# Releasing a packed-weight buffer after its last read instead of after the whole dequantization step

### Which function is being tuned?

```python
msb = w >> 4
lsb = (w & 15 ^ 8) - 8
g = jnp.concatenate([msb, lsb], axis=1).reshape(-1, GROUP)   # GROUP = 64
deq = g.astype(s.dtype) * s[:, None]
...
xn = _layernorm(x)                                  # x: (4, 2048, 4096)
s = attention(xn, wq, wk, wv, wo)                   # 32 heads, window 1024
a = jnp.einsum('bsd,hd->bsh', xn, W1)               # W1, W3: 11008 x 4096
b = jnp.einsum('bsd,hd->bsh', xn, W3)
h = jax.nn.silu(a) * b
f = jnp.einsum('bsh,dh->bsd', h, W2)
out = x + s * jax.nn.silu(f)
```

### What was edited?

A new semaphore counts each second read of a packed buffer (L740). The load into that buffer two units later waits for this count, instead of the count of finished units. Everything else is as before; the scale loads still wait for the finished unit.

```diff
@@ semaphores of the stage
             sDQ1 = S()
             sDQ3 = S()
+            sRDa = S()
@@ SP queue, packed loads
                             if nraw >= 2:
-                                s.wait_ge(deq_sem_of(nraw - 2).h,
-                                          deq_done_count(nraw - 2))
+                                s.wait_ge(sRDa.h, nraw - 1)
                             s.dma_start(
                                 out=bint(RW13[sl], w),
@@ DVE, one unit
                                         in0=bint(RW13[nraw % 2], w),
                                         scalar1=15, scalar2=8,
                                         op0=ALU.bitwise_and,
-                                        op1=ALU.bitwise_xor)
+                                        op1=ALU.bitwise_xor) \
+                            .then_inc(sRDa.inc().h, 1)
                         v.drain()
                         v.tensor_tensor(out=b16(dst + (2 * u) * w, w),
                                         in0=bint(TMPH[tp], w),
```

### Where does the old version spend its time?

One profiled execution on the slowest core, in us unless ns is written; L12 is line 12 of the kernel. 1 busy time (PEld: TensorE's weight loads), 2 busy tenths in 40 slices (PEclk: granted clock), 3 DMA queues, 4 the chain that ended last, 5 costly groups with the idle time before them and its releaser, 6 DMA issues.

```text
span 12116.0 us, 82817 instructions; the slowest of 8 cores (11847.7 to 12116.0 us)
## 1 busy us (share of the span) xinstructions
PE 7147.0 (59%) x26048; PEld 2728.9 (23%) x26048; DVE 3576.3 (30%) x6188; ACT 1137.7 (9%) x1761; POOL 2211.4 (18%) x2836
## 2 busy tenths in 40 slices
PE   2557544447777777777766666667744435435345
PEld 1222111113333333333321111123311112112112
DVE  3110111114444444444434444420122222222222
ACT  4000000000000000000023333320000000000000
POOL 2000000013333333333300000000122222222222
PEclk9667666667888888888976666678877667767667
DMA  9222333335555555555410000013466656556656
GB/s 76 35 33 32 45 46 48 47 55 120 112 116 113 113 114 115 115 119 117 107 38 6 7 9 6 7 29 56 82 118 120 121 111 117 110 107 119 111 105 121
DMA packets 1264424, 962.65 MB, mean 79 GB/s; under 512 B 899504, under 2 KB 969136, under 8 KB 1263808
## 3 DMA queue, kind: packets, MB, share of 16 engines
q0 software_dynamic: 963472, 502.69, 26.2%
q1 hardware_dynamic: 291312, 437.90, 17.0%
q10 hardware_dynamic: 9216, 16.78, 0.4%
HBM read 989.95 MB, written 56.13 MB: 86 GB/s over the span
## 4 chain that ended last, share of the span: by engine, by line
DMA 43%; PE 33%; DVE 11%; issue 5%; ACT 4%; DVEq 3%; POOL 2%; ACTq 0%; SPq 0%; POOLq 0%
DMA BI<-pk 14%; DMA B<-hact_h 11%; PE ps L422 10%; DMA B<-s2b 9%; PE ps L801 6%; PE ps L1204 4%; DMA B<-wq 4%; PE ps L1024 4%; PE ps L981 2%; PE ps L985 2%; DVE B L746 2%; DVE B L918 2%; PE ps L969 2%; DVE ps L914 2%; DVE B L750 2%
## 5 line engine op out<-in xcount | busy, mean ns | idle before, releaser
L801 PE MATMUL ps<-B 128*128 128x512 bf16 x11008 | 2535.0, 396 | 914.2 <-DVE B L767 655.0
L1204 PE MATMUL ps<-B 128*128 128x512 bf16 x5504 | 1587.6, 456 | 1828.8 <-DMA B<-hact_h 1088.8
L801 PEld LDWEIGHTS ps<-B 128*128 128x128 bf16 x11008 | 1109.7, 101 | 2339.6 <-issue 1255.9
L422 PE MATMUL ps<-B 128*128 128x512 bf16 x4096 | 1248.5, 480 | 428.6 <-DMA B<-wq 294.8
L1204 PEld LDWEIGHTS ps<-B 128*128 128x128 bf16 x5504 | 603.6, 112 | 2812.8 <-issue 2450.7
L1151 DVE TENSOR_SCALAR BI<-BI 128x512 int32<-128x512 int32 x344 | 148.8, 433 | 3015.1 <-DMA B<-s2b 2976.1
L422 PEld LDWEIGHTS ps<-B 128*128 128x128 bf16 x4096 | 470.9, 117 | 1182.0 <-issue 1158.5
L736 DVE TENSOR_SCALAR BI<-BI 128x512 int32<-128x512 int32 (+1 forms) x704 | 324.1, 460 | 1208.2 <-DMA BI<-pk 1186.9
L491 DVE TENSOR_TENSOR B<-B 128x512 f32<-128x512 bf16 x96 | 66.5, 693 | 2004.2 <-DMA B<-B 2004.2
L914 DVE TENSOR_TENSOR ps<-ps,B 128x512 f32<-128x512 f32 x800 | 509.9, 694 | 411.5 <-PE ps L969 410.7
L969 PE MATMUL ps<-B 128*128 128x512 bf16 x800 | 447.7, 594 | 260.3 <-ACT B L943 254.8
(11 more groups left out here) (80 smaller groups left out, 5179.5 us busy)
## 6 DMA issues: line engine op xcount, KB each, us to landing
B<-hact_h SPq DMA_DIRECT2D x688, 256.0 KB, 13.2
BI<-pk SPq DMA_DIRECT2D x672, 256.0 KB, 5.2
BI<-pk POOLq DMA_DIRECT2D x344, 256.0 KB, 4.4
B<-s2b POOLq DMA_DIRECT2D x688, 128.0 KB, 9.9
B<-s1b POOLq DMA_DIRECT2D x672, 128.0 KB, 6.0
B<-s3b POOLq DMA_DIRECT2D x672, 128.0 KB, 6.0
B<-ctx POOLq DMA_DIRECT2D x128, 256.0 KB, 5.9
B<-wq POOLq DMA_DIRECT2D x32, 1024.0 KB, 13.8
```

The lines of the kernel that those rows point to most:

```text
L422: ins = t.matmul(ps[:, 0:512], b16(WCOL[sl] + td * 128, 128), b16(rhs_off(kind, td, tc), 512), start=(td == 0), stop=(td == DT - 1))
L801: ins = t.matmul(ps[:, 0:512], b16(dst + td * w + thl * 128, 128), b16(XNQ + td * 1024 + tc * 512, 512), start=(td == 0), stop=(td == DT - 1))
L1204: ins = t.matmul(PSX[m][:, 0:512], b16(HACT6[n % 4] + m * 128, 128), b16(W2T6[n % 20], 512), start=(t2 == 0), stop=(t2 == HT - 1))
```

### What were the times without the change?

| | before |
|---|---|
| time, median of 3 runs | 12072.37 us (11949.83 to 12113.46) |
| profiled execution | 12118.56 us, span of its slowest core 12116.0 us |
| spans of the 8 cores | 11847.7 to 12116.0 us |
| PE busy | 7147.0 us (59%) |
| DVE busy | 3576.3 us (30%) |
| POOL busy | 2211.4 us (18%) |
| gate/up stage, 2767 to 6144 us | 3377 us: PE busy 2534.84, DVE 1559.39, PE clock 0.85, DMA share 0.53 |

### Did it help?

Run time went down by 2.3%.

| | before | after |
|---|---|---|
| time, median | 12092.92 us (10 runs) | 11901.14 us (9 runs) |
| ratio of the undisturbed runs | 1 | 0.9766, 95% interval 0.9679 to 0.9852 |
| profiled execution, span of its slowest core | 12116.0 us | 11819.0 us (time 11820.93 us) |
| gate/up stage, first to last matmul, cores 0 to 5 | 3360 to 3405 us | 3131 to 3170 us |
| the same on cores 6 and 7 | 3484 and 3487 us | 3327 and 3340 us |

In some executions the cores of one die run at a lower granted clock and take some per cent longer; these disturbed runs are left out of the ratio but not of the medians. The ratio is worth 12092.92 x 0.0234 = 283 us, with 179 to 388 us by its interval. The interval holds values on both sides of 2%, so the runs do not decide whether the gain is over 2%.

A forecast was written before the change was run, and what follows sets the result against it. The prediction took DVE's dequantization, paced by the packed buffers' load cycle, to bound the gate/up stage. A gain of 12 us a block, 250 us over 21 blocks, gave 11820 us, range 11640 to 12000 us.

The forecast's parts named there:

- Both dequantizations lie on the path: Gate/up stage: both dequantizations of a block, about 60 us each, lie on the path that sets the end.
- 0.65 us a unit if nothing changed, 0.4 us kept: Packed buffer's cycle: 0.65 us a unit saved at unchanged landings, 437 us over 21 blocks; 0.4 us expected to remain.
- DMA engines that would be about 0.8 busy: Dequantization stretches: the same bytes in less time raise DMA share from 0.65 to 0.69 to about 0.8, lengthening landings.
- The end set by the busy PE, 55.2 us: Dequantization beside the busy PE: the gain ends at 55.2 us of matmuls, 256 x 52.87/245.
- 12 us a block: Gate/up stage: gain counted for both dequantizations of a column block, 250 us over 21 blocks.
- The way to a slower end, scale loads crowded out: Gate/up scale loads: 0.15 us more wait for each of 704 units gives about 12180 us; slower by over 2%, chance 0.04.

### Why was the prediction right?

The forecast was 11820 us, 2.3% less, with 11640 to 12000 us as its range. Measured were a median of 11901.14 us and a ratio of 0.9766, interval 0.9679 to 0.9852, also 2.3% less. That the two agree to a tenth of a per cent is luck, as the interval is 1.7% wide; what the mechanism accounts for is told below.

**The main cause.** In the gate/up stage each of two packed buffers goes round a cycle of load, two integer reads, two multiplications, and this cycle paces DVE, the engine that dequantizes, which paces PE. Releasing the buffer after the reads takes both multiplications out of it. The cycle, which covers two units of 128 x 512 packed values, went from 7.89 to 7.19 us on average. A dequantization of one matrix of a block, 16 units, went from 59.8 to 55.3 us where PE is half idle beside it (first matrix) and from 59.3 to 53.6 us where it is busy (second matrix), 10.2 us a block together. About 0.4 us of it was lost in the rest of the block, and the stage's mean over the eight cores went from 3408 us to 3195 us, which is 213 us less for 21 full blocks and a half one. (The unchanged kernel's stage took 3455 us in another execution at a lower granted clock, with dequantizations of 60.2 and 59.5 us.) PE's granted clock was higher after on cores 0 to 5, 0.89 instead of 0.85 to 0.87, but that is not the cause: the stretch that PE's chains set for the most part, between the two dequantizations, took 38.0 us before and 37.7 us after. With the release moved back by one multiplication a third of the shortening was left (57.9 us against 59.55 before and 54.45 after). With four buffers and the old release DVE's wait for packed tiles fell from 1181.2 to 87.2 us on core 0, and a dequantization took 49 us. So it is the time that a load has, however it is given, and neither the semaphore nor anything else in the edit. (Part of the wait moved to the scale loads in that run: all waits for loads went from 1190.5 to 788.7 us.)

**Both dequantizations lie on the path: right.** The prediction read this from PE's two waits, one for the finished matrix and one for the product step, which DVE reaches only after a dequantization. Both fell, from 259.2 to 166.8 us and from 655.0 to 591.7 us on core 0, and both stretches became shorter on every core.

**0.65 us a unit if nothing changed, 0.4 us kept: the right mechanism, a little too large.** The prediction took the two multiplications out of the cycle, 0.65 us for each unit, and gave back a part for longer landings. Kept were 5.1 / 16 = 0.32 us. The landings of packed loads lengthened from 5.2 to 6.0 us: of the 1.37 us from the end of the second integer read to the end of the second multiplication that were taken out of a cycle of two units, 0.8 us came back as landing time, and (1.37 - 0.8) / 2 = 0.29 us is close to what was kept. The prediction put it down to DMA engines that would be about 0.8 busy; their mean share in the dequantizations of core 0 went from 0.65 to 0.72. That sharing makes the landings long was shown directly: without the second scale load of each unit they took 4.6 us and a dequantization 45 us.

**The end set by the busy PE, 55.2 us: mis-sized, and it bit elsewhere.** The prediction took 55.2 us of matmuls as a floor for the dequantization beside them, and counted 12 us a block; its own terms, 6.4 us and 60 - 55.2 = 4.8 us, give 11.2. That dequantization came to 53.6 us on average, below the floor. The chains start at once after the products, and DVE starts later: on core 0 after at 4405.63 us, 4.75 us after the end of its last product. The SP queue issues the first load only behind the stores of the products, and this load then takes 4.01 us to land (L768 is the product, L736 the first read of a unit; the chain, then DVE's timeline: start us, us, what):

```profile
4400.19 0.69 DVE B L768
4401.45 4.01 DMA BI<-pk
```

```profile
4405.63 0.43 DVE L736 TENSOR_SCALAR BI<-BI 128x512 int32<-128x512 int32 x1 [4.75 <-DMA BI<-pk]
```

So the floor for the dequantization itself is lower by these microseconds. Where the clock is lower PE did set the end of many blocks: on cores 6 and 7 the granted clock from 2800 to 5500 us was 0.77, and 0.89 on the others after. On core 7 DVE's wait for PE before a new matrix rose from 37.2 to 150.3 us, and its stage gained 147 us, where those of cores 0 to 5 gained 217 to 249 us. The mean of the eight cores is 213 us, where the forecast had 250 us.

The window of 2800 to 5500 us after, on cores 0 and 7 (length, busy us of PE, PEld, DVE, ACT and POOL, clock, DMA share, GB/s), and core 7's wait for PE before, then its waits after, over its stage:

```profile
2800.00:5500.00 2700.00, 2088.04 (x9339) 927.26 (x9338) 1332.20 (x2482) 88.38 (x148) 953.27 (x1169) 0.89 0.59 123
...
2800.00:5500.00 2700.00, 2311.37 (x8726) 951.23 (x8723) 1237.03 (x2327) 81.21 (x136) 880.28 (x1096) 0.77 0.56 115
```

```profile
DVE BI L736 <- PE ps L801: 37.2, 14, 5.0
```

```profile
DVE BI L736 <- DMA BI<-pk: 902.2, 467, 6.5
DVE B L768 <- PE ps L802: 665.6, 88, 10.4
PE ps L802 <- DVE B L768: 476.2, 21, 32.7
DVE BI L736 <- PE ps L802: 150.3, 19, 10.8
```

**The way to a slower end, scale loads crowded out: it hardly showed.** The prediction named a rival in which the scale loads land late behind the packed ones; it needed 0.15 us more for each of 704 units, 106 us. On core 0 after, DVE waited 16.9 us in all for scales over the stage, and 9.3 us before. It becomes the next limit once packed loads have more time: with four packed buffers these waits were 701.5 us on core 0.

**The whole time.** The stage accounts for 213 us by the mean of the cores, within the 179 to 388 us of the interval. In the profile after the down projection was shorter as well, 3031 us by the mean of the cores instead of 3250, as much as the stage gained. In two executions of the unchanged kernel it ranged from 2966 to 3474 us by core, and in kernels that leave it alone its mean went from 2995 to 3381 us, so nothing of it is put down to the change. The profile after was also a short execution: its cores took 11521 us on average, the least of twelve (mean 11647 us), and the unchanged kernel's took 11958, 12030 and 11914 us in three. Whether the change is worth more than the 213 us of its stage is open. It stays open too why the stretch beside the half-idle PE gained 4.5 us and the one beside the busy PE 5.7 us; no run isolates that.

The Trainium skill, DMA: Bandwidth & Descriptors, in its section "Issuing engines are not separate DMA queues", says that DMAs started by different engines run on the same 16 DMA engines and interleave. The traces agree: taking a load off the POOL queue brought the SP queue's landings from 6.0 to 4.6 us. The same page, in "Anatomy of one DMA — SWDGE (gpsimd) path", gives for one transfer about 2.0 us plus its bytes over 436 GB/s; an estimate from it for 256 KB is 2.6 us. The packed loads are issued on the other path, so it can only stand beside them: in the chain before, the first load of a stretch, sent after a stretch with a DMA share of 0.11 (3062 to 3098 us), took 2.85 us (below, start us, us, what), and the median was 5.2 us. By these two numbers, an estimate, about half of a landing in the steady stretch comes of the loads beside it.

```profile
3099.06 2.85 DMA BI<-pk
```

### What carries over to other kernels?

When an engine waits for loads into a few rotating buffers, write down the buffer's whole cycle (issue, landing, last read, release) and ask whether the release stands at the last read or only at the end of the step; what lies between is lost once for every round of the buffers. Reckon with part of the gain going back into longer landings when the DMA engines are already two thirds busy in such stretches, here 0.8 of 1.37 us. Read the size of the effect from all rounds and not from a few rows of a chain: here three rounds after against one before showed 1.4 us, and the mean of all 0.7 us. Then look at what is next in line before adding more: here the scale buffers, and PE itself on cores with a lower clock.

### What did the runs show of the hardware?

- Landing times depend on the traffic beside them below a full DMA share: packed loads of 256 KB took 4.6 us where the mean share in the dequantizations was 0.58, 5.2 us at 0.65, 6.0 us at 0.72, and 6.5 to 7.5 us at 0.84 (core 0; over 2800 to 5500 us as a whole the shares were 0.46, 0.54, 0.59 and 0.66).
- Cores that run the same program differ in granted clock within one execution: before, from 2800 to 5500 us, cores 6 and 7 had 0.77 and 0.76, cores 0 to 5 0.85 to 0.87. The clock records of these 2700 us hold three levels: cores 6 and 7 stood at 0.81 of full speed for 74 and 75% of the time and at full speed for 6 to 7%; cores 0 to 5 stood at full speed for 62 to 73%, at 0.81 for 0 to 13%, and all eight at half speed for 19 to 28%. The stretch between the dequantizations, where PE's chains set the time in every block, took 40.9 and 41.9 us on cores 6 and 7 and 36.1 to 37.9 us on the others, and the stage 3484 and 3487 us instead of 3360 to 3405 us.
- A PE that waits less doesn't always get a higher clock. On cores 0 to 5 it was 0.85 to 0.87 before, 0.89 after, and 0.92 to 0.93 with one scale load a unit, as the time at half speed fell from 25 to 28% to 21 to 23% and to 15%. With four buffers PE waited least, and six cores had only 0.78 to 0.79, at the 0.81 level for 84 to 89% of the time. What puts a core on that level no run isolates.
- The down projection, not touched by any of the kernels, took from 2692 to 3566 us by core over the six traces.
